# A two-layer cross network on one core: the work of the last step is dealt out anew, and so are loads and first products

## What was changed

In the last step VectorE takes chunk 8, which was ScalarE's, and GpSimd makes three large additions per tile in place of four. For the very last tile GpSimd adds up ScalarE's part down to 128 columns, VectorE adds its own two sums, and VectorE adds both into `x2`. At the head the two halves of W0 are first in one queue each (`w0a` in SyncE's, `w0b` in ScalarE's) and are summed, rounded and split in two parts, of two groups and five; TensorE runs five matmuls on the zeros of `diag`; GpSimd forms the last two groups of `z` of the first step; ScalarE rounds the chunks of W1 one group earlier, with chunk 6 ahead of `round_x1(0)`; the load of the second step's inputs stands behind W1's chunk 5 in the queue, not behind chunk 2; and VectorE takes the remainders of W1's last two chunks. Declarations of semaphores and waits that follow from this are left out of the diff.

```diff
--- before.py
+++ after.py
@@ -68,6 +68,16 @@
 OUT0_AT = X1_AT + 7
+POOL_FORMS = tuple(range(5, ZT))
+W0_PARTS = (slice(0, 2), slice(2, ZT))
+DVE_W1 = (CHUNKS - 2, CHUNKS - 1)
+POOL_W1 = tuple(q for q in range(CHUNKS) if q not in DVE_W1)
+WARM = 5
+
+
+LAST_STEP = NTILES - TILES
+
+
 PAIR_AT, SAVE_AT = 4, 6
 R_FROM, R_CHUNKS = CHUNKS + 8, 6
@@ -86,12 +96,24 @@
     return min(t * CHUNKS + c for t in range(TILES) for c in chunks if t * CHUNKS + c >= at)
+def chunks_of_act(tile):
+    return ACT_CHUNKS if tile < LAST_STEP else ACT_CHUNKS[:-1]
+
+
+def chunks_of_dve(tile):
+    return DVE_CHUNKS if tile < LAST_STEP else tuple(sorted(DVE_CHUNKS + ACT_CHUNKS[-1:]))
+
+
+def fields_through(tile, c):
+    return sum(fields_of(k).stop - fields_of(k).start for k in chunks_of_dve(tile) if k <= c)
+
+
 def act_through(tile, c):
-    return NA * tile + ACT_CHUNKS.index(c) + 1
+    return NA * tile - max(0, tile - LAST_STEP) + ACT_CHUNKS.index(c) + 1
 def dve_through(tile, c):
-    return ND * tile + sum(fields_of(k).stop - fields_of(k).start for k in DVE_CHUNKS if k <= c)
+    return ND * tile + CJ * max(0, tile - LAST_STEP) + fields_through(tile, c)
 def cin_kernel(nc, x_all, x_row, w0a, w0b, w1, w2, b0, b1, b2, out):
...
@@ -185,11 +210,16 @@
         block = ctx.enter_context(nc.Block())
-        z_first = [z[:, :], y[0][:, :, :].rearrange("p j h -> p (j h)")]
+        z_two = [z[:, :], y[0][:, :, :].rearrange("p j h -> p (j h)")]
+        z_first = [prod[POOL_FORMS.index(t)][:, :, :].rearrange("p j h -> p (j h)") if t in POOL_FORMS
+                   else z_two[t % 2] for t in range(ZT)]
         CHAIN = NA + 1
         DIAG_LOADS = 16 * TILE_B
         FIRST_SLOTS = (0, 2, 5, XSLOTS)
         LANDED = {1: 1, 2: 1, 3: 1, 4: 2, 5: 2, 6: 2}
+
+        def formed(g, t):
+            return ZT * g + t + 1 - (len(POOL_FORMS) if g else 0)
         def filled(tile, c):
             return (tile * CHUNKS + c) // BANKS + 1
@@ -211,15 +241,17 @@
                     sp.dma_start(diag[g % 2][rows, :, b, :],
                                  x_row[g * P + b * EMB:g * P + (b + 1) * EMB, :, :]).then_inc(s_diag[g % 2], 16)
+            sp.dma_start(w0_a[:, :, :].rearrange("p g m -> p (g m)"), w0a).then_inc(s_w0_in, 16)
             for q in range(3):
                 load_x(0, FIRST_SLOTS[q], FIRST_SLOTS[q + 1], s_first[q])
             load_xn(0)
             w1_v = w1.rearrange("k (j h) -> k j h", h=HID)
             for q in range(CHUNKS):
                 sp.dma_start(w1_f[:, fields_of(q), :], w1_v[:, fields_of(q), :]).then_inc(s_w1[q], 16)
-                if q == 2:
+                if q == 5:
                     load_x(1, 0, XSLOTS, s_x[1])
             sp.wait_ge(s_clear, 2)
+            sp.wait_ge(s_warm, 1)
             place_diag(0)
             for g in range(NSTEPS):
                 if g + 2 < NSTEPS:
...
@@ -303,11 +335,20 @@
                 if js.stop == FIELDS:
                     last.then_inc(s_r, 1)
-            pe.wait_ge(s_w0h, 1)
-            pe.wait_ge(s_w0l, 1)
+
+            pe.wait_ge(s_clear, 1)
+            zeros = diag[0][:, :, :, :].rearrange("n t b j -> n (t b j)")
+            for _ in range(WARM):
+                last = pe.matmul(y[1][:, :, :], zeros[:, 0:P], zeros[:, 0:STEP], start=True, stop=True)
+            last.then_inc(s_warm, 1)
             for t in range(ZT):
+                for n, part in enumerate(W0_PARTS):
+                    if t == part.start:
+                        pe.wait_ge(s_w0h, n + 1)
+                        pe.wait_ge(s_w0l, n + 1)
                 if t == FULL:
-                    pe.wait_ge(s_w0h, 3)
+
+                    pe.wait_ge(s_w0h, len(W0_PARTS) + 2)
                 sum_products(0, t)
             for tile in range(NTILES):
                 g, t = tile // TILES, tile % TILES
@@ -324,7 +365,10 @@
                         layer2(tile // GROUP_TILES - 1,
                                slice(n * FIELDS // R_CHUNKS, (n + 1) * FIELDS // R_CHUNKS))
                     if tile == 0:
-                        pe.wait_ge(s_w1l, c + 1)
+                        if c in DVE_W1:
+                            pe.wait_ge(s_w1d, DVE_W1.index(c) + 1)
+                        else:
+                            pe.wait_ge(s_w1l, POOL_W1.index(c) + 1)
                     layer1(tile, c)
             pair_sums(NTILES - 2)
             pair_sums(NTILES - 1)
@@ -334,7 +378,10 @@
         def _(act):
             def round_z(g, t, z=z[:, :]):
                 par = (g + t) % 2
-                act.wait_ge(s_z, ZT * g + t + 1)
+                if g == 0 and t in POOL_FORMS:
+                    act.wait_ge(s_zp, POOL_FORMS.index(t) + 1)
+                else:
+                    act.wait_ge(s_z, formed(g, t))
                 if g > 0 or t > 1:
                     act.wait_ge(s_sum0, ZT * g + t - 1)
                 rows = slice(0, P if t < FULL else LAST_ROWS)
...
@@ -374,31 +421,32 @@
                 act.wait_ge(s_w1[q], 16)
                 act.activation(w1_h[:, fields_of(q), :], w1_f[:, fields_of(q), :], ACT.Copy).then_inc(s_w1h, 1)
-            for dst, src in ((w0_a, w0a), (w0_b, w0b)):
-                act.dma_start(dst[:, :, :].rearrange("p g m -> p (g m)"), src).then_inc(s_w0_in, 16)
+            act.dma_start(w0_b[:, :, :].rearrange("p g m -> p (g m)"), w0b).then_inc(s_w0_in, 16)
             act.dma_start(b0_s[:, :], b0.rearrange("(h o) -> h o", o=1)).then_inc(s_consts, 16)
             act.dma_start(b2_s[:, :], b2.rearrange("(h o) -> h o", o=1)).then_inc(s_consts, 16)
             act.dma_start(b1_row[:, :], b1.rearrange("(o h) -> o h", o=1).to_broadcast([P, HID])).then_inc(s_consts, 16)
-            act.wait_ge(s_w0, 1)
-            act.activation(w0_h[:, :, :], w0_a[:, :, :], ACT.Copy).then_inc(s_w0h, 1)
             for t in range(ZT):
-                round_z(0, t, z_first[t % 2])
-                if t == 0:
-
-                    act.wait_ge(s_w0l, 1)
+                if t < len(W0_PARTS):
+                    act.wait_ge(s_w0, t + 1)
+                    act.activation(w0_h[:, W0_PARTS[t], :], w0_a[:, W0_PARTS[t], :], ACT.Copy).then_inc(s_w0h, 1)
+                round_z(0, t, z_first[t])
+                if t == 2:
+
+                    act.wait_ge(s_w0l, len(W0_PARTS))
                     for rows in (slice(0, NL), slice(LOW_ROW, LOW_ROW + NL)):
                         act.activation(w0_l[rows, FULL, :], w0_a[rows, FULL, :], ACT.Copy).then_inc(s_w0h, 1)
-                if t >= 2:
-                    round_w1(t - 2)
+                if t >= 1:
+                    round_w1(t - 1)
             act.wait_ge(s_consts, 3 * 16)
+            round_w1(ZT - 1)
             round_x1(0)
-            for q in range(ZT - 2, CHUNKS):
+            for q in range(ZT, CHUNKS):
                 round_w1(q)
             for tile in range(NTILES):
                 g, t = tile // TILES, tile % TILES
                 if t == 0:
                     act.wait_ge(s_xn[g % 2], 16 * (g // 2 + 1))
-                for c in ACT_CHUNKS:
+                for c in chunks_of_act(tile):
                     r = t * CHUNKS + c
                     if g + 1 < NSTEPS:
                         for k in range(ZT):
...
             save_pair(NTILES - 2)
@@ -451,16 +500,17 @@
             def weigh(tile, c):
                 g, t = tile // TILES, tile % TILES
                 bank = bank_of(tile, c)
+                first = fields_through(tile, c) - (fields_of(c).stop - fields_of(c).start)
                 for s in range(fields_of(c).stop - fields_of(c).start):
                     x = xn[g % 2][:, t, CJ * c + s:CJ * c + s + 1]
-                    f = CJ * DVE_CHUNKS.index(c) + s
+                    f = first + s
                     acc = acc_d[tile % 2][:, f % 2, :]
                     if f == 0 and tile >= 2:
                         dve.wait_ge(s_x2, tile - 1)
                     if s == 0:
                         dve.wait_ge(s_y[bank], filled(tile, c))
                     if f > 1:
-                        dve.wait_ge(s_dve, ND * tile + f - 1)
+                        dve.wait_ge(s_dve, dve_through(tile, c) - fields_through(tile, c) + f - 1)
                     if f == 1:
                         step = dve.tensor_scalar(acc, y[bank][:, s, :], x, None, ALU.mult)
                     else:
@@ -479,24 +529,40 @@
                 dve.tensor_scalar(out2[:, i * GROUP_B:(i + 1) * GROUP_B], r_ps[:, :], b2_16[:, 0:1], None,
                                   ALU.add).then_inc(s_out2, 1)
-            dve.wait_ge(s_w0_in, 2 * 16)
-            dve.tensor_tensor(w0_a[:, :, :], w0_a[:, :, :], w0_b[:, :, :], ALU.add).then_inc(s_w0, 1)
+            def sum_w0(n):
+                dve.wait_ge(s_w0_in, 2 * 16)
+                part = W0_PARTS[n]
+                dve.tensor_tensor(w0_a[:, part, :], w0_a[:, part, :], w0_b[:, part, :], ALU.add).then_inc(s_w0, 1)
+
+            def low_w0(n):
+                dve.wait_ge(s_w0h, n + 1)
+                part = W0_PARTS[n]
```

(69 more changed lines are left out.)

## What the kernel has to compute

```python
def _cin_layer(X0, Xi, W, b):              # X0 [1024, 39, 16]
    Wr = W.reshape(H, F0_, Fi)
    return jnp.einsum('hjk,bjd,bkd->bhd', Wr, X0, Xi) + b[None, :, None]
Xi = X0
for W, b in [(W0, b0), (W1, b1), (W2, b2)]:     # H = 128 each
    Xi = _cin_layer(X0, Xi, W, b)
    res.append(Xi.sum(axis=2))
return jnp.concatenate(res, axis=1)             # [1024, 384], f32
```

## Baseline

| | before |
|---|---|
| median of 3 runs | 1195.35 us (1194.69 to 1196.35) |
| the profiled execution | 1196.66 us, span 1194.9 us |
| granted TensorE clock, mean over the span | 0.993 |
| TensorE busy | 1165.6 us (98%), 5328 matmuls |
| weight loads of TensorE busy | 952.2 us (80%) |
| VectorE busy | 1029.4 us (86%) |
| ScalarE busy | 905.6 us (76%) |
| GpSimd busy | 983.3 us (82%) |
| chain that ended last | TensorE 93%, VectorE 4%, issue 1%, DMA 1%, GpSimd 1% |

### One profiled run, no edit

The page is one execution under the profiler, slowest core; times in us unless marked ns, Lnnn a source line. Parts: engine busy times, 40 slices in busy tenths (PEclk is TensorE's granted clock), DMA queues, the critical chain, the costliest instruction groups (busy, mean ns, idle before and its releaser), DMA issues.

```text
span 1194.9 us, 20407 instructions
## 1 busy us (share of the span) xinstructions
PE 1165.6 (98%) x5328; PEld 952.2 (80%) x5328; DVE 1029.4 (86%) x2965; ACT 905.6 (76%) x2958; POOL 983.3 (82%) x912
## 2 busy tenths in 40 slices
PE   4999999999999999999999999999999999999996
PEld 2888888788887888788887888888888788887885
DVE  5999996999879998899979999799996999969972
ACT  4888885788768886788857888588885788857882
POOL 4989996899868997789978899689896899968983
PEclk9999999999999999999999999999999999999998
DMA  8322221122221122221122221122220222202001
GB/s 299 154 86 86 86 84 38 51 86 85 86 83 27 63 86 85 83 85 33 57 86 84 84 85 44 46 85 85 84 85 3 86 86 86 84 12 76 7 1 53
DMA packets 32837, 89.73 MB, mean 75 GB/s; under 512 B 22096, under 2 KB 26448, under 8 KB 28496
## 3 DMA queue, kind: packets, MB, share of 16 engines
q1 hardware_dynamic: 32000, 87.45, 20.3%
q10 hardware_dynamic: 720, 0.98, 0.3%
HBM read 86.84 MB, written 1.57 MB: 74 GB/s over the span
## 4 chain that ended last, share of the span: by engine, by line
PE 93%; DVE 4%; issue 1%; DMA 1%; POOL 1%; ACT 0%; POOLq 0%; ACTq 0%; DVEq 0%
PE y L253 23%; PE y L255 23%; PE y L254 23%; PE r_ps L301 6%; PE pair_ps L290 6%; PE x_ps L253 4%; PE x_ps L255 4%; PE x_ps L254 4%; DVE acc_d L467 2%; DVE z L423 1%; PE x_ps L266 1%; DMA w_b<-w0b 1%; POOL acc_a L541 1%; DVE z_l L436 1%; DVE out L447 0%
## 5 line engine op out<-in xcount | busy, mean ns | idle before, releaser
L541 POOL TENSOR_TENSOR acc_a<-acc_a,prod 128x512 f32<-128x512 f32 x512 | 694.7, 1357 | 131.1 <-ACT prod L361 82.6
L361 ACT ACTIVATE prod<-y,xn 128x128 f32<-128x128 f32 x2048 | 584.7, 374 | 171.8 <-PE y L255 142.7
L467 DVE SCALAR_TENSOR_TENSOR acc_d<-y,xn,acc_d 128x128 f32<-128x128 f32 x2176 | 616.4, 341 | 69.9 <-PE y L255 66.5
L253 PE MATMUL y<-w_h,x_h 128*128 128x512 f32 (+1 forms) x1280 | 534.3, 417 | 2.7 <-DVE x_l L442 1.7
L255 PE MATMUL y<-w_h,x_l 128*128 128x512 f32 (+1 forms) x1280 | 498.2, 389 | 0.0
L254 PE MATMUL y<-w_l,x_h 128*128 128x512 f32 (+1 forms) x1280 | 497.5, 389 | 0.0
L253 PEld LDWEIGHTS y<-w_h,x_h 128*128 128x128 f32 x1280 | 241.3, 189 | 67.7 <-DVE acc_d L467 11.2
L254 PEld LDWEIGHTS y<-w_l,x_h 128*128 128x128 f32 x1280 | 241.9, 189 | 54.8
L255 PEld LDWEIGHTS y<-w_h,x_l 128*128 128x128 f32 x1280 | 240.9, 188 | 50.5
L361 ACT ACTIVATE acc_a<-y,xn 128x128 f32<-128x128 f32 x512 | 146.6, 370 | 34.3 <-PE y L255 28.9
L423 DVE TENSOR_TENSOR z<-xa 128x512 f32<-128x512 f32 x189 | 171.2, 906 | 0.2
(11 more groups left out here) (34 smaller groups left out, 518.8 us busy)
## 6 DMA issues: line engine op xcount, KB each, us to landing
xa<-x_all SPq DMA_DIRECT2D x31, 2304.0 KB, 8.6
diag<-x_row SPq DMA_DIRECT2D x256, 10.0 KB, 2.0
xn<-x_row SPq DMA_DIRECT2D x32, 80.0 KB, 8.0
w_s<-w SPq DMA_DIRECT2D x1, 2496.0 KB, 14.4
pair<-w SPq DMA_DIRECT2D x9, 256.0 KB, 15.4
out<-out SPq DMA_DIRECT2D x3, 512.0 KB, 2.6
xa<-x_all SPq DMA_DIRECT2D x1, 1024.0 KB, 10.5
xa<-x_all SPq DMA_DIRECT2D x1, 768.0 KB, 7.7
```

Source lines behind the costliest of these rows:

```text
L253: pe.matmul(out_, w_h, m_h, start=start, stop=False)
L361: last = act.activation(dst[:, s, :], y[bank][:, s, :], ACT.Copy, scale=xn[g % 2][:, t, CJ * c + s:CJ * c + s + 1])
L467: step = dve.scalar_tensor_tensor(out=acc, in0=y[bank][:, s, :], scalar=x, in1=acc if f else b1_row[:, :], op0=ALU.mult, op1=ALU.add)
L541: return pool.tensor_tensor(out_, in0, in1, ALU.add)
```

## Measured

The edit hardly moved the run time (-0.26%).

| | before | after |
|---|---|---|
| median | 1195.77 us (1194.67 to 1196.38, 18 runs) | 1192.61 us (1190.62 to 1194.19, 18 runs) |
| ratio to before | | 0.9974, 95% interval 0.9967 to 0.9981 |
| the profiled execution | 1196.66 us, span 1194.9 us | 1194.19 us, span 1192.4 us |

The kernel is 3.2 us faster where 6 were forecast, 0.3 us outside the range. The execution that was profiled is the slowest of the 18, so its trace shows a gain of 2.5 us. From the page of the changed kernel: the span; busy time, share and instructions by engine; and the shares of the chain that ended last.

What follows compares the result with a forecast made beforehand. TensorE was taken to bound the kernel, so only the ends pay: tail 4.3 + clock 0.7 + head 1.0 = 6.0 us off 1195.35, thus 1189.4 us, range 1186.5 to 1192.3.

Steps and rivals of the forecast that it cites:

- Only both ends count: Whole kernel: TensorE nearly never stands still from layer 1's begin at 26.55 us to the tail, so only both ends pay.
- The tail's `x2` 4.3 us sooner: Tail: GpSimd's last addition ends near 1171.9, VectorE's fields near 1173.3; `x2` at about 1174.0 instead of 1178.34, saving 4.3 us.
- The clock gives back about 0.7 us: Tail's pair matmuls and first part of layer 2: less idle before them avoids the lower clock, returning about 0.7 us.
- The first groups start some 3 us sooner: Head, layer 0: first groups start some 3 us earlier, but the zeros' clock gain is spent by layer 1.
- W1's chunk 6, behind the 2.36 MB load: Head: chunk 6 lands about 23.2; rounding it and `x1` ends near 24.6 against 25.6, so layer 1 begins 1.0 us earlier.
- The way to no gain: Head: late chunk 6, layer 1 2 us later at lower clock, stalled first banks: 1195.8 us; within 0.2% had chance 0.08.
- What an earlier layer 1 is worth: Head: layer 1's begin about 1.0 us earlier was counted as 1.0 us off the kernel's time.

## Looking back

### Why the prediction was right in the tail and wrong in the head

**The measured outcome and its cause.** The change takes 3.2 us off (1195.77 to 1192.61 us; ratio 0.9974, 0.9967 to 0.9981) where 6.0 were forecast, and all of it comes from the last step: `x2` of the last tile is done 3.20 us after TensorE's last chunk in place of 7.82. With the last step's change alone the kernel took 1191.85 us, 4.2 us less than before. The new head gives part of it back; the intervals of the two ratios meet at 0.9967, so this rests on the traces more than on the times: layer 1 begins 1.5 us later than before, at 28.04 us, since VectorE's product for group 4 of `z`, which has two inputs in SBUF, stood for 4.14 us beside three back-to-back GpSimd operations that read SBUF. With GpSimd held back until VectorE had formed its groups the product took 0.70 us and layer 1 began at 25.88.

The Trainium skill names this contention in "SBUF — State Buffer", section "Who interferes with whom": a VectorE instruction with two SBUF inputs contends with a GpSimd instruction that reads SBUF, and the port pair that the two share is an exclusive lock. The traces agree (0.70 us without, 4.14 us with) and show more: the wait here lasted through three GpSimd instructions, not one.

Point by point:

- *Only both ends count, since TensorE is never idle between them.* Nearly right: tiles 4 to 83 and 88 to 127 kept their pace. But tiles 84 to 87 became 1.4 us longer, which was not foreseen: there the kernel before had once escaped a delay that stands behind its six other uses of layer 2, and behind all seven in the changed kernel (last section).
- *The tail's `x2` 4.3 us sooner, with VectorE the later engine.* Right: 4.62 us.
- *The clock gives back about 0.7 us.* In the change's own trace it was 0.62 us in the pair products and 0.55 us in layer 2, but that is as much luck as foresight. With the same tail and the same idle time of 2.0 us before the pair products, the kernel with the last step's change alone took 1.38 and 11.34 us for the two, 0.1 us more than before, and three other traces 0.81 and 8.97, 2.8 us less. The shorter idle did not settle the clock.
- *The first groups start some 3 us sooner, and the clock that the products on zeros win is spent by layer 1.* The first group started 2.1 us sooner, its products at 0.47 and 0.39 us in place of 0.77 and 0.63, with no effect on the end: behind VectorE's standstill the next products took 0.80 and 0.63 (from 20.92).
- *W1's chunk 6, behind the 2.36 MB load, is the last thing that layer 1 waits for; layer 1 begins 1.0 us sooner.* This is the step that failed: the term of +1.0 us came out as 1.5 us the other way at layer 1's begin, and 2.2 us at tile 3. The arrival was sized well: 23.2 us forecast, and where ScalarE waited for it, it went on at 23.76. But that came last only in the kernel with GpSimd held back (layer 1 0.7 us sooner than before). In the full change the last group of `z` came later still. The sum had no term for VectorE's products being stretched beside GpSimd, although the trace before shows one of them at 1.68 us, right behind the start of GpSimd's remainders (the two lines below the list). The change moves GpSimd's remainders forward onto those products and puts two groups into SBUF.
- *The way to no gain: chunk 6 late, layer 1 2 us later and at the lower clock, and W1's remainders on VectorE stalling the first banks.* Layer 1 did begin 1.5 us later and at the lower clock, but chunk 6 was not the reason. The remainders are a real cost, but a hidden one: taking the two off VectorE brought tile 3 forward by 1.15 us where the head was otherwise mended, and by nothing in the full change.
- *What an earlier layer 1 is worth.* The prediction counted it in full. With the head mended (GpSimd held back, ScalarE in its old order, W1's remainders all on GpSimd), layer 1 began 1.6 us sooner than before and tile 3 ended 0.2 us sooner, mostly since the earlier start fell into a lower granted clock (0.53 in place of 0.64 over the first stretch). That kernel took 1190.81 us, a ratio of 0.9956 beside 0.9955 for the last step's change alone: even mended, the new head shows no gain in time.

VectorE's stretched product in the trace before, and GpSimd's remainders beside it:

```profile
16.91 4.65 POOL L547 TENSOR_TENSOR w_l<-pair,w_h 128x512 fp32r<-128x512 f32 x3 [13.91 <-ACT w_h L375]
...
17.07 1.68 DVE L423 TENSOR_TENSOR z<-xa 128x512 f32<-128x512 f32 x1
```

In the two profiled executions: 5.8 us saved behind the last chunk, 2.2 us lost up to tile 3, 1.4 us in tiles 84 to 87, and 0.3 us won in between, 2.5 us in all.

### What to carry to other kernels

Work moved to GpSimd is not free while VectorE runs operations with two SBUF inputs beside it: ahead of moving work to GpSimd, or moving GpSimd's work forward, list VectorE's operations with two SBUF inputs that will run beside it, and look in the trace of before for one of them that is already stretched. Hold GpSimd back by a wait, or keep one input in PSUM. An earlier start of the bound engine is worth what it gets done in the time won, at the clock and with the free buffers that it finds there. And where one place has become slower, compare it with its like in the kernel before: the delay may have stood everywhere else all along.

### What the runs showed of the hardware that was not expected

GpSimd's back-to-back operations can keep VectorE out for several of them: 4.14, 3.98 and 4.15 us in three kernels, for operations of 0.7 us. They need not: in the kernel before, the product of 1.68 us got in behind one of them, and with GpSimd held back and ScalarE in its old order the remainder of group 5 took 1.26 us beside five (19.60). What decides between one and several is not shown.

A shift of 0.3 us between the engines goes with 1.4 us of TensorE's time, and it does so all along both kernels. From the last chunk of a step to that of the next (four tiles, without layer 2) TensorE takes 33.7 us, but 35.1 in the step behind each use of layer 2. Of seven such steps the kernel before has six at 35.10 to 35.14 us and one, tiles 84 to 87, at 33.70; the changed kernel has all seven at 35.07 to 35.14. What tells them apart is the first product of the next step on VectorE. In the kernel before it took 1.76 us in an ordinary step of that kind, and 0.69 us at tile 84, where GpSimd's next addition began only behind it and was stretched (1.63 us, elsewhere 1.29):

```profile
929.20 1.76 DVE L423 TENSOR_TENSOR z<-xa 128x512 f32<-128x512 f32 x1
```

```profile
785.64 0.69 DVE L423 TENSOR_TENSOR z<-xa 128x512 f32<-128x512 f32 x1
```

```profile
785.83 1.63 POOL L541 TENSOR_TENSOR acc_a<-acc_a,prod 128x512 f32<-128x512 f32 x1
```

After the change, at the same place, GpSimd's addition had begun 0.09 us ahead of the product:

```profile
787.61 1.29 POOL L616 TENSOR_TENSOR acc_a<-acc_a,prod 128x512 f32<-128x512 f32 x1
```

```profile
787.70 1.76 DVE L472 TENSOR_TENSOR z<-xa 128x512 f32<-128x512 f32 x1
```

In the long steps of these two kernels GpSimd's additions for the tile before begin 2.49 to 2.51 us ahead of its last chunk, at the step that escaped 2.21. All six traces with the new head have the delay at tiles 84 to 87, and neither of the two with the old head does; why the old head escapes it there stays open. The delay itself is the larger prize: six times 1.4 us in the kernel before and seven in the changed one, an estimate of 8 to 10 us from these rows, more than either end of the kernel gave. No run tried to remove it.
